# A grouped convolution block on eight cores: x laid out in DRAM by quarters of the channels

## The chip, the cores and the metric

The kernel runs as one program on all 8 cores of one Trainium2 chip; each core takes 4 of the 32 images and the cores exchange nothing. The metric is the device time of the slowest core in microseconds (us). A core's engines are named as in the profile: PE (matmul, with PEld for its weight loads), DVE (vector), ACT (scalar), POOL (GpSimd) and SP (sync, which here issues every DMA).

## What is computed

The input is a float32 tensor of 32 images of 56 x 56 pixels with 512 channels. A core's share of it is 25.69 MB, and so is its share of the output. Cut to what matters:

```python
h = group_conv1x1(x, w1, b1)                 # 512 -> 128 channels, 8 groups
h = relu(bn(h, bn1))
h = channel_shuffle(h, 8)
h = bn(bn(depthwise3x3(h, dw_w, dw_b), bn2), bn3)
h = bn(group_conv1x1(h, w2, b2), bn4)        # 128 -> 512 channels, 8 groups
return relu(x + h)
```

## The kernel before

Channels lie on the partitions, 128 at a time: the 512 channels are four quarters (`KC` = 4). A core's 4 images are cut into 18 chunks of rows (`CHUNKS`): the first two and the last two are 7 rows high (392 pixels), the other 14 are 14 rows high (784 pixels). All of x stays on chip in `x_sb`: a chunk begins at `place(c)` and holds, on each partition, the four quarters one after the other, `pixels(c)` floats each. The output overwrites x in the same place and is stored from there.

In DRAM the host has laid out a chunk partition by partition. Partition p's piece is contiguous: four quarters of 784 pixels of 4 bytes, 12544 bytes (6272 in a chunk of 7 rows). `dram` (L190) gives this view of a chunk, for loads and for stores, and `on_chip` (L195) the view in `x_sb`. A load (`load`, L229) moves one chunk in one DMA; a store (`store`, L237) moves two quarters of a chunk of 14 rows, or a whole chunk of 7 rows, so that all 32 stores have rows of 6272 bytes.

The work of a chunk runs over four engines. PE does the first convolution from `x_sb` (L471, `conv1`), once the chunk's load has landed; ACT applies bn1 and relu into `r_sb` (L317). The centre tap of the depthwise convolution starts `s_sb` (on ACT, L328, or on DVE, L402), and DVE adds the eight other taps (L414). ACT puts x plus a bias into PSUM (L338), PE adds the second convolution to it (L484), and ACT applies the last relu back into `x_sb` (L344); for the last chunk DVE does that (L450). The order on PE and ACT is written out in `TURNS`, in which the first convolution of a chunk runs some turns ahead (`LEADS`). Setting up the constants and a scaled copy of the second weights takes the first microseconds, partly in the part of `x_sb` that the last chunk fills later.

The order of the transfers is SP's program. It issues the constants (L239) and then the 18 loads in order, with at most three of them under way (`OUTSTANDING`: a load waits until the third before it has landed); the last load also waits until the scaled weights are copied out of its place. After the loads come the 32 stores in order of the chunks. The first six wait for one of the last four loads, the later ones for an earlier store: at most six under way, and two for stores 18 to 24 (`LEVELLED`). Each also waits until its quarters are finished (L236, or L234 for the last chunk). At the end SP waits for the last stores (L253).

Of the kernel before, what the change touches and what calls it, by code (L numbers as in the profile page):

```python
# [11 lines left out]
P = 128  # L12
IMAGES, H, W, C = 32, 56, 56, 512
# [3 lines left out]
KC = C // P  # L17
# [48 lines left out]
def pixels(c):  # L66

    return (CHUNKS[c][2] - CHUNKS[c][1]) * W


def first_pixel(c):
    return CHUNKS[c][0] * H * W + CHUNKS[c][1] * W


def place(c):
    return KC * first_pixel(c)
# [55 lines left out]
def build(nc, x, consts, out):  # L132
    ctx = ExitStack()
    with ctx:
# [3 lines left out]
        def sem(name):  # L138
            return ctx.enter_context(nc.semaphore(name))
# [24 lines left out]
        loaded = [sem(f"loaded{c}") for c in range(N_CHUNKS)]  # L164
# [25 lines left out]
        def dram(buf, c, lo=0, hi=KC):  # L190

            whole = buf[first_pixel(c) * C:(first_pixel(c) + pixels(c)) * C].rearrange("(p f) -> p f", p=P)
            return whole[:, lo * pixels(c):hi * pixels(c)]

        def on_chip(c, lo=0, hi=KC):  # L195
            return x_sb[:, place(c) + lo * pixels(c):place(c) + hi * pixels(c)]

# [28 lines left out]
        @block.sync  # L226
        def _(sp):
            def load(c):
                sp.dma_start(on_chip(c), dram(x, c)).then_inc(loaded[c], 16)  # L229

            def store(n):
                c, lo, hi = STORES[n]
                if c == N_CHUNKS - 1:
                    sp.wait_ge(last_out_ready, hi)  # L234
                else:
                    sp.wait_ge(out_ready, c * KC + hi)  # L236
                sp.dma_start(dram(out, c, lo, hi), on_chip(c, lo, hi)).then_inc(stored[n], 16)  # L237

            sp.dma_start(const_sb[:, :], consts).then_inc(consts_in, 16)  # L239
            for c in range(N_CHUNKS):  # L240
                if c >= OUTSTANDING:
                    sp.wait_ge(loaded[c - OUTSTANDING], 16)
                if c == N_CHUNKS - 1:
                    sp.wait_ge(w2_ready, 1)
                load(c)
            for n in range(len(STORES)):
                if n < STORES_BEHIND_LOADS:
                    sp.wait_ge(loaded[N_CHUNKS - 4 + min(n, 3)], 16)
                else:
                    sp.wait_ge(stored[n - (STORES_OUT_LEVELLED if n in LEVELLED else STORES_OUT)], 16)  # L250
                store(n)
            for n in range(len(STORES)):
                sp.wait_ge(stored[n], 16)  # L253
# [48 lines left out]
        def _(act):  # L302
# [28 lines left out]
            def seed(t, u):  # L331
                c, k = u // KC, u % KC
                if u == 0:
                    act.wait_ge(bias4_ready, 1)
                    act.wait_ge(banks_open, 2 * PAIRS)
                wait_for_pair(act, t)
                act.wait_ge(loaded[c], 16)
                nc.scalar.activation(pair(t), by_bank(on_chip(c, k, k + 1)), ACT.Identity,  # L338
                                     bias=bias4[:, k:k + 1]).then_inc(seeded, 1)
# [212 lines left out]
```

## Time and profile before

| | us |
|---|---|
| median of 3 runs | 158.87 |
| lowest and highest of them | 158.16, 159.12 |
| the profiled execution, its own time | 158.25 |
| its span, slowest of 8 cores (core 2) | 156.5 |
| spans of the other cores | 155.0 to 156.4 |

The profiled execution was timed like any other run; its span is what the profiler shows of the slowest core, from the first to the last instruction, and the time outside it is 1.75 us. All times in the rows below are microseconds from the start of the core's span. The DMA share is the mean busy share of the core's 16 DMA engines; since a packet counts whole in the slice in which it starts, a short stretch can show more than 1.

### The profile page before, as it was taken

What the parts mean: (1) busy time and instruction counts of PE and PEld (TensorE: products, weight loads), DVE (VectorE), ACT (ScalarE), POOL (GpSimd) and SP (SyncE); (2) the same over time, 40 slices, a digit from 0 to 9 for tenths busy, and PEclk for the clock granted to TensorE, in tenths of its full rate; (3) what the DMA queues carried; (4) which work ended last, traced back from release to release, by engine and by line L of the source; (5) the groups of instructions that cost most, each with busy time, mean ns of one, the idle gap of its engine ahead of it and who ended that gap; (6) DMA issues with size and microseconds to landing.
All of it is one profiled execution on the core that took longest, in us unless ns stands there. A gap on an engine that the chain in (4) does not pass through costs nothing.

```text
span 156.5 us, 1732 instructions; the slowest of 8 cores (155.0 to 156.5 us)
## 1 busy us (share of the span) xinstructions
PE 128.2 (82%) x528; PEld 53.9 (34%) x528; DVE 131.9 (84%) x172; ACT 127.1 (81%) x172; POOL 8.3 (5%) x30
## 2 busy tenths in 40 slices
PE   6371877979999999999999998999978869999300
PEld 2000322324434433434435342435433435533100
DVE  0639589999999999999999999999999999991400
ACT  3014379999999999999999999999998968999100
POOL 4286000000000000000000000000000000000000
PEclk9999999999999999999999999999999978999985
DMA  5999999999999999999999999999998795999994
GB/s 133 253 314 346 340 330 321 321 350 352 321 352 330 346 324 331 356 340 330 314 391 414 343 352 346 349 354 344 357 351 278 309 390 202 422 369 343 348 354 168
DMA packets 7353, 51.61 MB, mean 330 GB/s; under 512 B 816, under 2 KB 944, under 8 KB 5552
## 3 DMA queue, kind: packets, MB, share of 16 engines
q1 hardware_dynamic: 7344, 51.50, 95.4%
q8 instruction: 4, 0.07, 0.2%
q14 instruction: 5, 0.04, 0.1%
HBM read 25.81 MB, written 25.69 MB: 329 GB/s over the span
## 4 chain that ended last, share of the span: by engine, by line
DVE 54%; issue 16%; DMA 8%; PE 8%; ACT 6%; SPq 1%; DVEq 0%
DVE s_sb L414 52%; DMA x_sb<-x 8%; PE ps L484 6%; ACT ps L338 2%; DVE s_sb L402 2%; ACT x_sb L344 2%; PE ps L471 2%; ACT s_sb L328 1%; ACT r_sb L317 1%; SPq L229 1%; DVE x_sb L450 0%; SPq L239 0%; DVEq L421 0%
## 5 line engine op out<-in xcount | busy, mean ns | idle before, releaser
L414 DVE SCALAR_TENSOR_TENSOR s_sb<-r_sb,const_sb,s_sb 128x770 f32<-128x770 f32 (+7 forms) x144 | 123.2, 920 | 3.6 <-ACT r_sb L317 1.6
L484 PE MATMUL ps<-s_sb,w_sb 128*128 128x392 f32 x256 | 97.7, 518 | 8.8 <-DVE s_sb L414 4.2
L484 PEld LDWEIGHTS ps<-s_sb,w_sb 128*128 128x128 f32 x256 | 45.1, 192 | 61.4 <-ACT ps L338 22.6
L338 ACT ACTIVATE ps<-x_sb,work_sb 128x784 f32<-128x784 f32 (+1 forms) x72 | 64.8, 902 | 1.3 <-POOL work_sb L299 1.3
L344 ACT ACTIVATE x_sb<-ps 128x784 f32<-128x784 f32 (+1 forms) x68 | 53.7, 818 | 3.2 <-PE ps L484 3.2
L471 PE MATMUL ps<-x_sb,const_sb 128*32 128x392 f32 x256 | 27.5, 544 | 8.0 <-DMA x_sb<-x 8.0
L317 ACT ACTIVATE r_sb<-ps,work_sb 128x784 f32<-128x784 f32 (+1 forms) x18 | 17.5, 975 | 10.8 <-PE ps L471 10.8
L471 PEld LDWEIGHTS ps<-x_sb,const_sb 128*32 128x32 f32 x256 | 6.8, 114 | 26.1 <-issue 16.9
L328 ACT ACTIVATE s_sb<-r_sb,work_sb,const_sb 128x784 f32<-128x784 f32 (+1 forms) x11 | 11.4, 1035 | 0.1
L402 DVE TENSOR_SCALAR s_sb<-r_sb,const_sb,work_sb 128x784 f32<-128x784 f32 (+1 forms) x7 | 4.4, 625 | 3.2 <-ACT r_sb L317 3.2
L450 DVE TENSOR_SCALAR x_sb<-ps 128x392 f32<-128x392 f32 x4 | 2.3, 567 | 3.8 <-PE ps L484 3.8
L491 PE MATMUL ps<-s_sb 1*128 1x512 bf16 x8 | 3.6, 626 | 1.4 <-POOL s_sb L268 1.4
L374 DVE TENSOR_SCALAR sq_in<-const_sb 128x7 f32<-128x7 f32 x1 | 0.2, 171 | 3.7 <-DMA const_sb<-consts 3.7
L296 POOL TENSOR_SCALAR x_sb<-x_sb,work_sb 128x128 f32<-128x128 f32 x4 | 2.9, 741 | 0.1
L491 PEld LDWEIGHTS ps<-s_sb 1*128 1x128 bf16 x8 | 1.0, 136 | 3.0 <-issue 1.7
L304 ACT ACT_TABLE_LOAD x1 | 1.3, 1283 | 0.8 <-PEq L538 0.8
L293 POOL COPY x_sb<-const_sb 64x16 f32<-64x16 f32 x8 | 1.7, 215 | 0.5
L304 ACT ACTIVATE sq_out<-sq_in 128x7 f32<-128x7 f32 x1 | 0.2, 207 | 1.8 <-DVE sq_in L374 1.8
L461 PEld LDWEIGHTS ps<-x_sb 128*128 128x128 f32 x8 | 1.0, 197 | 1.3 <-issue 1.3
L461 PE MATMUL ps<-x_sb 128*128 128x128 f32 x8 | 1.2, 294 | 0.0
L308 ACT COPY w_sb<-ps 128x512 f32<-128x512 f32 x1 | 0.6, 563 | 0.0
L268 POOL MEMSET s_sb<- 1x512 bf16 x1 | 0.5, 514 | 0.3 <-POOLq L538 0.3
(29 smaller groups left out, 6.4 us busy)
## 6 DMA issues: line engine op xcount, KB each, us to landing
out<-x_sb SPq DMA_DIRECT2D x32, 784.0 KB, 11.1
x_sb<-x SPq DMA_DIRECT2D x14, 1568.0 KB, 14.2
x_sb<-x SPq DMA_DIRECT2D x4, 784.0 KB, 8.8
const_sb<-consts SPq DMA_DIRECT2D x1, 117.5 KB, 2.9
```

Of the source, the lines that this page charges most:

```text
L296: nc.gpsimd.tensor_scalar(diagonal[:, k], ident, scale4[:, k:k + 1], None, ALU.mult)\
L317: nc.scalar.activation(by_bank(r_rows(lo, hi)), pair(t), ACT.Relu, bias=bias1, scale=scale1).then_inc(r_ready, 1)
L328: nc.scalar.activation(s_rows(lo, hi), r_rows(lo, hi), ACT.Identity, bias=beta, scale=tap_column(0, 0)).then_inc(centred_act, 1)
L338: nc.scalar.activation(pair(t), by_bank(on_chip(c, k, k + 1)), ACT.Identity, bias=bias4[:, k:k + 1]).then_inc(seeded, 1)
L344: nc.scalar.activation(by_bank(on_chip(c, k, k + 1)), pair(t), ACT.Relu).then_inc(out_ready, 1)
L402: nc.vector.tensor_scalar(s_rows(lo, hi), r_rows(lo, hi), tap_column(0, 0), beta, ALU.mult, ALU.add).then_inc(centred_dve, 1)
L414: nc.vector.scalar_tensor_tensor(dst, rows(r_rows(lo + dr, hi + dr), dc), tap_column(dr, dc), dst, ALU.mult, ALU.add).then_inc(done, 1)
L450: nc.vector.tensor_scalar(by_bank(on_chip(N_CHUNKS - 1, k, k + 1)), pair(TURNS.index(("x", u))), 0.0, None, ALU.max).then_inc(last_out_rea ...
L461: last = nc.tensor.matmul(ps[:, 2 * (t % PAIRS), k * P:(k + 1) * P], w2_wide[:, k * P:(k + 1) * P], diagonal[:, k], start=(k == 0), stop=T ...
L471: last = nc.tensor.matmul(bank(t, h)[2 * MID * k:2 * MID * (k + 1)], w1_sb[:, k], x_sb[:, at:at + HALF], start=True, stop=True)
L484: last = nc.tensor.matmul(bank(t, h), w2_sb[:, k * P:(k + 1) * P], s_rows(top, top + HALF_ROWS), start=False, stop=True, skip_group_check= ...
L491: nc.tensor.matmul(ps[:, b], zeros[0:1, 0:P], zeros[:, :], start=True, stop=True).then_inc(banks_open, 1)
```

## The change

The host lays a chunk out by quarters: first the 128 partitions' pixels of the first quarter, then those of the second, and so on. A chunk of 14 rows in DRAM is then four blocks of 128 rows of 3136 bytes (1568 bytes for a chunk of 7 rows), and a partition's four rows lie 401,408 bytes apart (200,704). A load is still one DMA per chunk, now with three dimensions on both sides: 128 partitions, 4 quarters, and the pixels. The new function `dram_by_quarter` gives its view. In `x_sb` everything lies where it lay, and the stores and the output's layout are as before. No instruction is added, taken away or moved on any engine.

```diff
+        def dram_by_quarter(buf, c):
+
+            whole = buf[first_pixel(c) * C:(first_pixel(c) + pixels(c)) * C]
+            return whole.rearrange("(k p f) -> p k f", k=KC, p=P)
+
@@
             def load(c):
-                sp.dma_start(on_chip(c), dram(x, c)).then_inc(loaded[c], 16)
+                sp.dma_start(on_chip(c).rearrange("p (k f) -> p k f", k=KC), dram_by_quarter(x, c)).then_inc(loaded[c], 16)
@@
-        chunks = [x_cores[core, first_pixel(c):first_pixel(c) + pixels(c)].transpose(2, 1, 0).reshape(-1)
+        chunks = [x_cores[core, first_pixel(c):first_pixel(c) + pixels(c)].transpose(1, 2, 0).reshape(-1)
                   for c in range(N_CHUNKS)]
```

## Rows read from the trace of the kernel before

**Rows 1.** The page's head: busy time of each engine, and DMA by slice.

```profile
PE 128.2 (82%) x528; PEld 53.9 (34%) x528; DVE 131.9 (84%) x172; ACT 127.1 (81%) x172; POOL 8.3 (5%) x30
...
DMA  5999999999999999999999999999998795999994
```

**Rows 2.** The queue in use, whole span: packets, MB, share of 16 engines.

```profile
q1 hardware_dynamic: 7344, 51.50, 95.4%
```

**Rows 3.** Waits of SP's queue: us in total, times, longest us.

```profile
SPq L229 <- DMA x_sb<-x: 66.0, 15, 5.6
SPq L237 <- DMA out<-x_sb: 43.5, 19, 10.9
...
SPq L236 <- ACT x_sb L344: 3.8, 2, 3.0
SPq L234 <- DVE x_sb L450: 2.3, 1, 2.3
```

**Rows 4.** The chain that ended last, two pieces: start us, us, what.

```profile
2.17 12.91 DMA x_sb<-x
...
146.38 0.57 DVE x_sb L450
```

**Rows 5.** SP from 63.9: start, us, issue; below each, KB and us to landing.

```profile
63.96 0.33 SPq L229 DMA_DIRECT2D x_sb<-x  x1
...
x_sb<-x SPq DMA_DIRECT2D x1, 1568.0 KB, 14.2
...
68.43 0.33 SPq L229 DMA_DIRECT2D x_sb<-x  x1
...
x_sb<-x SPq DMA_DIRECT2D x1, 784.0 KB, 12.4
...
73.50 0.33 SPq L229 DMA_DIRECT2D x_sb<-x  x1
...
x_sb<-x SPq DMA_DIRECT2D x1, 784.0 KB, 9.3
...
147.02 0.33 SPq L237 DMA_DIRECT2D out<-x_sb  x1
...
out<-x_sb SPq DMA_DIRECT2D x1, 784.0 KB, 9.0
```

**Rows 6.** DMA in the window 124 to 128 us: packets, queue share, issues.

```profile
DMA packets 289, 1.61 MB, mean 403 GB/s; under 512 B 32, under 2 KB 32, under 8 KB 288
...
q1 hardware_dynamic: 288, 1.61, 97.7%
...
out<-x_sb SPq DMA_DIRECT2D x2, 784.0 KB, 5.9
```

**Rows 7.** Windows; last three columns: PE clock, DMA share, GB/s.

```profile
20.00:70.00 50.00, 46.48 (x220) 19.00 (x220) 49.46 (x55) 48.59 (x68) 0.00 (x0) 1.00 1.01 337
...
80.00:85.00 5.00, 5.00 (x27) 2.19 (x27) 4.89 (x7) 5.00 (x8) 0.00 (x0) 1.00 1.00 415
85.00:122.00 37.00, 34.25 (x142) 14.97 (x142) 36.51 (x41) 36.36 (x48) 0.00 (x0) 1.00 0.98 338
122.00:136.00 14.00, 12.13 (x33) 6.48 (x32) 13.82 (x19) 11.91 (x16) 0.00 (x0) 0.88 0.83 337
136.00:147.00 11.00, 9.78 (x26) 3.88 (x24) 6.96 (x13) 9.21 (x17) 0.00 (x0) 1.00 1.02 360
```

**Rows 8.** DMA in the window 20 to 70 us: packets and queue share.

```profile
DMA packets 1507, 16.87 MB, mean 337 GB/s; under 512 B 162, under 2 KB 162, under 8 KB 162
...
q1 hardware_dynamic: 1503, 16.82, 100.1%
```

**Rows 9.** Core 6, DMA from 2.2 to 2.5 us: the constants' rows of 940 bytes.

```profile
DMA packets 80, 0.06 MB, mean 204 GB/s; under 512 B 15, under 2 KB 80, under 8 KB 80
...
q1 hardware_dynamic: 80, 0.06, 62.2%
```

**Rows 10.** DMA in the window 82.8 to 110 us, stores alone.

```profile
DMA packets 1730, 9.67 MB, mean 355 GB/s; under 512 B 191, under 2 KB 191, under 8 KB 1728
```

## The prediction

> **What bounds the kernel now.** I read the page's head first, then the DMA lines by slice, then what the sync engine's queue waits for, then the chain that ended last, then windows over the stages. The head shows no engine above 84%, but the DMA line stands at nine tenths or more in nearly every slice and the one queue in use fills 95.4% of sixteen engines' span [rows 1, 2]. All transfers are issued by SP in program order, and its waits say who paces them: 66.0 us in 15 waits of a load for an earlier load, 43.5 us in 19 waits of a store for an earlier store, and only 3.8 + 2.3 us for ACT or DVE [rows 3]. So the program is a string of loads followed by a string of stores, each limited by transfers.
>
> The chain of waits looks different at first sight: it begins with 12.91 us of waiting for the first loads and then lies almost wholly on DVE, whose last instruction starts at 146.38 [rows 4]. But the last store, issued at 147.02, lands 9.0 us later, at 156.0 [rows 5], while a store with only one other beside it takes 5.9 us [rows 6]. So it queued for about 3.1 us behind other stores: DVE has that much slack, and the end is set by the transfers. The windows agree: from 136 to 147 us the DMA share is 1.02 at 360 GB/s [rows 7].
>
> The stretch to look at for this change is the load stretch. From 20 to 70 us the DMA share is 1.01 at 337 GB/s [rows 7]. At that rate the 25.69 MB of x need 76.2 us. What gives way there is not the engines alone. In 20 to 70 us there are 1503 packets of which 162 are short (semaphore writes and the like), so 1341 rows of 12544 bytes, in 100.1% of 16 x 50 us: 597 ns each [rows 8]. The engines' own pace is better. With two stores out, 256 rows of 6272 bytes took 97.7% of 16 x 4 us, 244 ns each, at 403 GB/s [rows 6]. The constants' load, on another core, gives a short row: 65 rows of 940 bytes in 62.2% of 16 x 0.3 us, 45.9 ns each at most [rows 9]. A line through these two is 37.2 ps per byte and 11 ns per row, an estimate from the two. By it a 12544-byte row would need 478 ns; the other 119 of the 597 ns are waiting for something that the cores' reads share. Where reads and writes mix, from 80 to 85 us, the same engines move 415 GB/s [rows 7], so that limit belongs to a stretch of reads alone.
>
> **The change part by part.** It adds and removes no instruction, wait or byte; the compute engines read the same x_sb addresses. Of a load's two patterns the source changes: rows of 784 pixels of one quarter, 3136 bytes, four per partition, where one row of 12544 bytes stood; in the four half-height chunks 1568 bytes instead of 6272. The partition stays the outermost dimension, so each of the 16 engines still gets 8 partitions.
>
> *Rows.* Before, an engine handles 18 loads x 8 = 144 rows of x; after, 576. The 432 more rows at 11 ns are 4.75 us per engine. This is the upper bound, if every one of them lengthens the stretch.
>
> *Cover.* A full chunk's partition then needs 4 x (11 + 116.7) = 511 ns of the engine's own time, still 86 ns below the 597 that the shared reads allow; a half chunk's 4 x (11 + 58.3) = 277 against 298, half of 597. If the 119 ns are a queue for a full path, all of the 4.75 us vanish in it: lower bound of this term 0. The cover is gone if the path gives more than 394 GB/s (597 : 511 times 337), as it does only in the mixed stretch.
>
> *Which value.* The nearest row is what half-length rows do now. The last full load is issued at 63.96 and lands after 14.2 us, at 78.2; the last two, with rows of 6272 bytes, are issued at 68.43 and 73.50 and land at 80.8 and 82.8 [rows 5]. That is 1.61 MB in 4.6 to 4.7 us, 342 to 349 GB/s against 337, though the full price of twice as many rows would be 11 in 597 ns, 1.8% slower. So I stand near the lower end. But the wait is a mean; some rows run at the engine's pace and pay in full. I take a quarter: +1.2 us.
>
> *Shared path.* Whether shorter rows change what the shared path itself delivers is not in the trace. Bounds: upwards, 355 GB/s would be a gain of 3.9 us (below); downwards 4.9 us (below). I take nothing and keep both ends.
>
> *SP.* A load occupies its queue 0.33 us now [rows 5]. Should four times the rows cost four times that, the first three issues would end some 3 us later than now, while the first load alone runs past 7 us; later, SP sits in waits of 66 us. Bounds 0 to 1 us, taken as 0.
>
> *What passes on.* A later end of the loads moves every store by as much: from 85 us on a store is issued when one lands, the thinner stretch of two stores at a time included (share 0.83, 337 GB/s, 122 to 136 us [rows 7]), and it catches up nothing, since its pace is that of landings. So the term goes to the end one for one. At the start, 24 rows per engine of the first three loads become 96, at most 0.8 us later for the first link of the chain [rows 4]. That shifts DVE's end, which has 3.1 us of slack: 0.
>
> Sum: 158.25 (the profiled execution: 156.5 of span and 1.75 around it) + 1.2 = 159.45. That execution lies 0.62 below the median of 158.87, against which I forecast: 160.1.
>
> **The rivals.**
>
> *The price in full.* The 119 ns are not a queue but stalls that come in series with the engine's own work, and each added row adds its 11 ns. For it speaks that engines are always occupied in the stretch [rows 8], so an engine that takes longer has no idle time to give; against it the two half loads [rows 5]. Place: the load stretch; it decides when the load rate falls towards 317 GB/s. Time: 158.87 + 4.75 = 163.6.
>
> *Ragged rows.* 12544 is 49 x 256, so every row began at a multiple of 256 bytes; 3136 is 49 x 64 and 1568 is 49 x 32, so in a full chunk 3 rows of 4 and in a half chunk 7 of 8 do not: 336 + 112 = 448 rows per engine. If a ragged start costs the shared path what a row costs an engine, 11 ns, nothing hides it, since that path is the limit: 4.9 us. With half of it on top of the forecast: 162.5. In today's trace every second 6272-byte row starts off such a boundary and the two half loads lose nothing visible, but 8 rows per engine are too few to tell. The Trainium skill, DMA: Bandwidth & Descriptors (How a descriptor splits into AXI transactions), says that reads go out in aligned pieces of 256 bytes and that the bytes of the first piece before a row's start are fetched for nothing. By it, on average 96 bytes are wasted per 3136, 3.1% of the load stretch or an estimated 2.3 us; no run here shows it yet.
>
> *Shorter rows share better.* An engine now stays 597 ns in one row; with the quarters it changes between four places 401,408 bytes apart within that time, and collisions between sixteen engines and the other cores get shorter. For it speaks that rows of 6272 bytes run faster than full ones in pure stretches: 355 GB/s as stores from 82.8 to 110 us [rows 10], and the half loads above; against it that stores are not reads, and that from 85 to 122 us they average 338 [rows 7]. At 355 the loads would take 72.4 us, 3.9 us less, and half of that less gives 156.9; the slack of DVE would let 3.1 us of it through. The Trainium skill, same page (iDMA fabric — 4 AXI ports for 8 engines, asymmetric across TPBs), lists about 702 GB/s for two cores that stream loads together in 4 KiB rows, 351 for each. The sum by it would be 25.69 MB in 73.2 us, 3.0 us less; this trace's 337 with longer rows lies below that figure.
>
> *It doesn't do what it says.* If the four blocks and not the partitions were spread over the engines, four would carry a load, at 6272 : 244 = 25.7 GB/s each, 103 in all, and the loads alone would take 250 us. The partition leads both patterns, so I hardly count it.
>
> **How the numbers follow.** The forecast has 0.45, with a range of its own from 158.6 to 161.3. The price in full has 0.20, ragged rows 0.13, better sharing 0.20, the wrong spread 0.02. A change of 1%, 1.6 us, is about what a measurement of this kernel can tell from none. Faster by more: 0.18, nearly all of better sharing. Within: 0.43, that is 0.41 of the forecast and 0.02 of sharing. Slower by more: 0.39, that is 0.20 + 0.13 + 0.02 and 0.04 of the forecast's upper end. The range runs from 156.3, which holds most of better sharing, to 163.8, which holds the price in full.
>
> **What would show it.** Right: the queue's packets rise from 7344 by 6912; the GB/s of 20 to 70 us fall from 337 to about 332; the last load lands near 84 instead of 82.8; stores keep their rates; DVE ends by 147.8. Wrong: load rates below 325 (full price or ragged starts, told apart by whether rows of equal length that start at multiples of 256 bytes run faster) or above 343 (better sharing); a load stretch that moves while the end doesn't, or store stretches that change, would break the step that passes the term on.

## The result and the profile after

The changed kernel takes 162.71 us (median of 10 runs, 162.28 to 163.40) against 158.79 for the first kernel beside it: a ratio of 1.0254, with a 95% interval of 1.0223 to 1.0286. It is slower by 4.0 us (0.0254 times 158.79), where I had forecast some 1.2. Its profiled execution took 163.04 us, with a span of 161.3 on core 6.

From the page: the engines, the DMA line by slice and the queue in use, to be held against [rows 1, 2].

```profile
PE 127.5 (79%) x528; PEld 54.0 (33%) x528; DVE 132.1 (82%) x172; ACT 127.0 (79%) x172; POOL 8.1 (5%) x30
...
DMA  3999999999999999999999999999999588999995
...
q1 hardware_dynamic: 14256, 51.50, 94.7%
```

The engines are busy for as long as before within 1 us. The packets rose from 7344 to 14256, by the 6912 that the added rows are. Next, what SP's queue waits for (us in total, times, longest us), against [rows 3].

```profile
SPq L234 <- DMA x_sb<-x: 70.0, 15, 5.7
SPq L242 <- DMA out<-x_sb: 43.1, 19, 10.8
...
SPq L239 <- DVE x_sb L455: 0.4, 1, 0.4
```

Loads wait 4.0 us longer for loads than before (66.0). Stores wait for stores as they did (43.5), and the wait for DVE has shrunk from 2.3 to 0.4 us: the time came in with the loads and moved the stores further behind the compute chain. The wait for ACT (3.8 us before) is gone from the list too. Windows over the stages show the same (the last two columns are DMA share and GB/s), against [rows 7].

```profile
20.00:70.00 50.00, 46.59 (x225) 19.66 (x222) 47.67 (x53) 48.10 (x66) 0.00 (x0) 1.00 0.99 322
...
90.00:118.00 28.00, 26.99 (x116) 11.66 (x115) 27.68 (x31) 28.00 (x37) 0.00 (x0) 1.00 1.02 347
...
122.00:136.00 14.00, 11.28 (x39) 5.79 (x39) 13.82 (x18) 13.08 (x18) 0.00 (x0) 1.00 0.76 297
...
136.00:147.00 11.00, 10.81 (x30) 5.09 (x30) 8.26 (x16) 10.29 (x19) 0.00 (x0) 1.00 1.00 359
```

The load stretch fell from 337 to 322 GB/s, below the 325 that the prediction had named as a sign of the full price or of ragged starts. Two store stretches run at 347 and 359, as before (350 and 360 in the same windows). Between 122 and 136 us the rate is lower, 297 in place of 337, because the stores reach their stage of two under way later and the window cuts another part of it: from the landing of the 18th store to that of the 25th, the mean of the eight cores is 15.5 us, after 16.1 before. Last, SP's issue of the last load and of the last store, each with KB and us to landing, against [rows 5].

```profile
78.20 0.37 SPq L234 DMA_DIRECT2D x_sb<-x  x1
...
x_sb<-x SPq DMA_DIRECT2D x1, 784.0 KB, 9.7
...
148.20 0.76 SPq L242 DMA_DIRECT2D out<-x_sb  x1
...
out<-x_sb SPq DMA_DIRECT2D x1, 784.0 KB, 12.6
```

The last load lands at 87.9 instead of 82.8 (5.1 us later, on another core), the last store at 160.8 instead of 156.0. On the mean of the eight cores the last load lands 4.7 us later (82.6 before, 87.3 after) and the last store 4.0 us later. That last store now spends 12.6 us between issue and landing, 3.6 more than before: compute was ready for it 1.2 us later on this core than on the one shown before, and 1.5 us later on the mean, so the end is not set by compute.

### The profile page after: what moved, and what is told of

It reads as the page before. It is cut to its first block, busy times and chain, and to the rows that moved or that the text cites. A ratio compares the mean times of both kernels' runs of the same rounds, so it can differ in the third digit from the quotient of the medians.

```text
span 161.3 us, 1732 instructions; the slowest of 8 cores (158.6 to 161.3 us)
## 1 busy us (share of the span) xinstructions
PE 127.5 (79%) x528; PEld 54.0 (33%) x528; DVE 132.1 (82%) x172; ACT 127.0 (79%) x172; POOL 8.1 (5%) x30
## 2 busy tenths in 40 slices
DMA packets 14265, 51.61 MB, mean 320 GB/s; under 512 B 816, under 2 KB 2992, under 8 KB 14256
## 3 DMA queue, kind: packets, MB, share of 16 engines
q1 hardware_dynamic: 14256, 51.50, 94.7%
## 4 chain that ended last, share of the span: by engine, by line
DVE 56%; issue 15%; DMA 9%; PE 6%; ACT 4%; SPq 1%; DVEq 0%
DVE s_sb L419 53%; DMA x_sb<-x 9%; PE ps L489 4%; DVE s_sb L407 2%; PE ps L476 2%; ACT x_sb L349 1%; ACT ps L343 1%; ACT s_sb L333 1%; ACT r_sb L322 1%; SPq L234 1%; DVE x_sb L455 0%; SPq L244 0%; DVEq L426 0%
## 5 line engine op out<-in xcount | busy, mean ns | idle before, releaser
L489 PE MATMUL ps<-s_sb,w_sb 128*128 128x392 f32 x256 | 96.2, 511 | 8.5 <-DVE s_sb L419 5.0
L489 PEld LDWEIGHTS ps<-s_sb,w_sb 128*128 128x128 f32 x256 | 44.5, 189 | 60.4 <-ACT ps L343 21.3
L476 PE MATMUL ps<-x_sb,const_sb 128*32 128x392 f32 x256 | 27.5, 544 | 10.1 <-DMA x_sb<-x 10.1
L466 PEld LDWEIGHTS ps<-x_sb 128*128 128x128 f32 x8 | 1.8, 328 | 1.3 <-issue 1.3
L466 PE MATMUL ps<-x_sb 128*128 128x128 f32 x8 | 2.0, 430 | 0.0
## 6 DMA issues: line engine op xcount, KB each, us to landing
x_sb<-x SPq DMA_DIRECT2D x4, 784.0 KB, 10.1
```

What stands on the lines that cost most here:

```text
L466: last = nc.tensor.matmul(ps[:, 2 * (t % PAIRS), k * P:(k + 1) * P], w2_wide[:, k * P:(k + 1) * P], diagonal[:, k], start=(k == 0), stop=T ...
L476: last = nc.tensor.matmul(bank(t, h)[2 * MID * k:2 * MID * (k + 1)], w1_sb[:, k], x_sb[:, at:at + HALF], start=True, stop=True)
L489: last = nc.tensor.matmul(bank(t, h), w2_sb[:, k * P:(k + 1) * P], s_rows(top, top + HALF_ROWS), start=False, stop=True, skip_group_check= ...
```

## The experiments

Three theories were to be told apart. *Price per row*: every row costs its engine a fixed time in series, wherever it lies. *Ragged starts*: the rows that begin off a 256-byte boundary cost. *Far places*: the jumps between four blocks cost. Each experiment ran beside the first kernel; extra times are the ratio less one, times the first kernel's median beside it. The diffs are excerpts: the host's order of the data, which follows the views, is left out.

**More and fewer rows.** Two rows of 6272 bytes per partition instead of four (in the half chunks two of 3136), and eight of 1568 (784). `ROWS` takes the place of `KC` in the view; the host's order follows.

```diff
-            return whole.rearrange("(k p f) -> p k f", k=KC, p=P)
+            return whole.rearrange("(k p f) -> p k f", k=ROWS, p=P)
```

> Two rows of 6272 bytes per partition (3136 in the half chunks), in two blocks: 288 rows per engine, 144 more than the first kernel. Price per row: 158.8 + 1.6 = 160.4 us. Places far apart, if one change of place per partition is enough: 162 or more. Ragged starts (every second row): 159.5 to 160.5.

> Eight rows of 1568 bytes per partition in place of four of 3136 (784 in the half chunks), in eight blocks: 1152 rows per engine, 1008 more than the first kernel. Price per row at 11 ns in series: 158.8 + 11.1 = about 170 us, load rate from 20 to 70 us about 300 GB/s. A wait that hides rows as long as the engine's own pace (8 x 69 = 554 ns) stays under 597: no worse than the changed kernel, about 163. Ragged starts (7 of 8 rows off the grid, twice as many): about 167.

Two rows: 159.87 us against 158.42, ratio 1.0092 (1.0070 to 1.0115). Eight: 167.9, ratio 1.0597 (1.0568 to 1.0625). With the changed kernel that makes extra times of 1.46, 4.03 and 9.46 us for 144, 432 and 1008 added rows per engine: 10.1, 9.3 and 9.4 ns per row. The price is proportional to the number of rows. These runs don't tell rows from ragged starts, since each added row is also one more that begins off a 256-byte boundary (16 rows per engine do in the first kernel; 160, 448 and 1024 do here). The windows from 20 to 70 us, of two rows and of eight, give the rates between which the changed kernel's 322 lies:

```profile
20.00:70.00 50.00, 47.19 (x219) 18.87 (x217) 47.91 (x53) 47.04 (x66) 0.00 (x0) 1.00 1.00 334
```

```profile
20.00:70.00 50.00, 47.20 (x212) 19.22 (x204) 46.36 (x52) 46.12 (x64) 0.00 (x0) 1.00 0.99 300
```

From a rate comes the time of 12544 bytes on one engine: 16 x 12544 / 337 is 596 ns for one row, and 601, 623 and 669 ns for two, four and eight. Less the engine's own pace by the line of the prediction (478, 489, 511 and 554 ns), 118, 112, 112 and 115 ns are left. The wait that I had taken for a cover stays about the same, however long the engine itself needs.

These are means. The traces also hold the time of every single row; over all cores from 20 to 70 us, the loads' rows took:

| bytes of a row | kernel | most frequent time, ns | share of rows within 3 ns of it | mean, ns |
|---|---|---|---|---|
| 12544 | first | 469 | 55% | 593 |
| 6272 | two rows | 239 | 73% | 300 |
| 3136 | changed | 124 | 86% | 153 |
| 1568 | eight rows | 66 | 92% | 82 |

The most frequent times lie on a line of 36.7 ps per byte and 9 ns per row, close to the estimate of the prediction. So most rows of the load stretch do not wait at all, and the wait is that of a minority. What the mean has above the most frequent time is, per 12544 bytes, 124, 122, 117 and 132 ns: shorter rows do not shorten that wait. And a row that does not wait has nothing to hide 9 ns in: 432 of them are 3.9 us, and 4.0 were measured.

**On the boundary, far and near.** Two kernels with the changed kernel's rows, but in DRAM at a pitch of 3328 bytes (1792 in the half chunks), so that every row begins at a multiple of 256. In the first the rows lie in four blocks, in the second one behind the other, partition by partition.

```diff
+            whole = buf[x_start(c):x_start(c + 1)].rearrange("(k p f) -> p k f", k=KC, p=P)
+            return whole[:, :, 0:pixels(c)]
```

> Quarters as in the changed kernel, but every row of x in DRAM begins at a multiple of 256 bytes (row pitch 3328 and 1792 bytes, the gaps are not loaded). Price per row (about 11 ns for each of the 432 added rows, wherever it lies): as the changed kernel, 162.7 us, rows of 3136 bytes again at about 153 ns on the mean, 322 GB/s from 20 to 70 us. Ragged starts: most of the loss goes, 159 to 160.5 us, 330 GB/s or more. Places far apart: as the changed kernel, 162.7 us.

> Four rows per partition as in the changed kernel, but lying one behind the other in DRAM, partition by partition as before, at a pitch of 3328 and 1792 bytes. Price per row: 162.7 us. Ragged starts: 159 to 160.5 us, as the run with far rows on the grid. Places far apart: 158.8 to 160 us, while far rows on the grid stay at 162.7.

Far: 162.43, ratio 1.0257 (1.0231 to 1.0283). Near: 162.07, ratio 1.0246 (1.0217 to 1.0276). Both are where the changed kernel is, within their intervals, at 323 and 321 GB/s. Neither the boundary nor the distance is what the quarters pay for. In both, rows also have a gap behind them, which could have cost what the boundary gave back; the single rows speak against that. In the changed kernel 86% of the rows of 3136 bytes take 124 ns within 3 ns, though only a quarter of them begin on the boundary, and with every row on the boundary the most frequent time is 124 ns again, for 85% of them.

**Long rows off the boundary.** The first kernel, with 64 bytes of gap behind each partition's piece.

```diff
+def x_pitch(c):
+    return KC * pixels(c) + 16
```

> The first kernel with its one long row per partition, but with 64 bytes of gap behind each row in DRAM, so that three of four rows of 12544 bytes begin off the 256-byte grid; no row is added. Price per row: no change, 158.4 us. Ragged starts at up to 11 ns each: up to 1.2 us more, 159.6.

158.76 against 157.94, ratio 1.0050 (1.0030 to 1.0069): 0.8 us, between the two expectations. This kernel does lose a little: 108 of 144 rows begin off the boundary, 92 more than in the first kernel, and 0.8 us would be 9 ns for each of these. But its rows take as long as before (469 ns most often, 594 on the mean), and the run changes two things at once, the starts and the gaps. With the quarters, putting the rows on the boundary gave nothing back that the measurement can tell. Which of the two costs the 0.8 us, and how, stays open.

**More loads under way.** The changed kernel with `OUTSTANDING = 6`.

> The changed kernel with up to six loads under way in place of three. If the rows' price came from engines that run out of queued rows between loads, the rate from 20 to 70 us rises from 322 towards 337 GB/s and the time falls to 159 or 160. If the price is per row: 162.5, and 322 GB/s.

162.10 against 157.94, ratio 1.0255 (1.0232 to 1.0279), at 323 GB/s. SP could not get all six under way: from the fifth load on, an issue took between 0.9 and 10.5 us in place of 0.4, and in the middle of the stretch four loads were under way while the fifth was being issued. That is still more than three, and the rate did not rise: the engines did not lack queued rows.

**The first nine, the last nine.** Quarters for half of the chunks, 216 added rows each time; the other half as in the first kernel.

```diff
-                sp.dma_start(on_chip(c).rearrange("p (k f) -> p k f", k=KC), dram_by_quarter(x, c)).then_inc(loaded[c], 16)
+                if c < 9:
+                    sp.dma_start(on_chip(c).rearrange("p (k f) -> p k f", k=KC),
+                                 dram_by_quarter(x, c)).then_inc(loaded[c], 16)
+                else:
+                    sp.dma_start(on_chip(c), dram(x, c)).then_inc(loaded[c], 16)
```

> Quarters only for the first nine chunks (two of 7 rows and seven of 14), the later nine as in the first kernel: 216 more rows per engine instead of 432. Price per row of about 9.4 ns, passed on one for one: 2.0 us more than the first kernel, near 160.2. If the end were set by the compute chain that the first chunks feed: all of the 4 us, 162.3.

> Quarters only for the last nine chunks: again 216 more rows per engine. Price per row passed on one for one: 2.0 us, the same as with the first nine. If the first chunks carried the loss: 0 to 0.5 us.

First nine: 160.90 against 158.71, ratio 1.0140 (1.0123 to 1.0157), 2.2 us. Last nine: 161.26, ratio 1.0170 (1.0141 to 1.0199), 2.7 us. Half of the rows cost a little more than half of the 4.0, and it does not matter whether the compute chain starts on those chunks: the term reaches the end through the string of transfers. Within the first of these kernels the rate changes where the rows do:

```profile
20.00:45.00 25.00, 22.01 (x116) 9.74 (x120) 23.27 (x27) 23.50 (x35) 0.00 (x0) 1.00 0.98 318
52.00:70.00 18.00, 17.55 (x71) 7.31 (x70) 17.82 (x21) 18.00 (x24) 0.00 (x0) 1.00 1.00 338
```

Up to 45 us it loads quarters, at 318 GB/s; from 52 us long rows, at 338.

**Reads and writes side by side.** I had read the 415 GB/s between 80 and 85 us [rows 7] as a sign that the wait belongs to reads alone. So the first and the changed kernel were run with stores issued among the loads, one behind each load from the seventh on; the loop of the other stores, not shown, begins behind these:

```diff
                 load(c)
+                if c >= FIRST_MIXED:
+                    store(c - FIRST_MIXED)
```

> The first kernel with long rows, but from the seventh load on SP issues one store behind each load, so that reads and writes share a longer stretch; each later store waits only for its quarters and for the sixth store before. If the wait of about 117 ns per 12544 bytes belongs to reads (or writes) going out together on all cores, the mixed stretch runs at about 400 GB/s, the transfers stop setting the end, and the compute chain does: DVE's end near 147 us of span plus one store of 4 to 6 us, so 152 to 154 us. If it belongs to each transfer whatever goes beside it: about 158.

> The changed kernel with the same interleaving of stores. If the price of the added rows reaches the end only because the string of transfers sets it, it disappears here: within 0.7 us of the mixed kernel with long rows. If the price also comes in through the chunks that the compute chain waits for: 1.5 us or more above it.

Long rows: 163.41 against 157.94, ratio 1.0323 (1.0296 to 1.0349). Quarters: 165.81, ratio 1.0489 (1.0446 to 1.0532). The expectation of 152 to 154 failed wholly, and the other one, about 158, was too low as well. The windows of the kernel with long rows show it:

```profile
20.00:70.00 50.00, 43.11 (x195) 18.18 (x195) 49.00 (x54) 43.00 (x60) 0.00 (x0) 0.93 1.01 326
70.00:100.00 30.00, 29.56 (x129) 12.66 (x128) 29.65 (x34) 30.00 (x39) 0.00 (x0) 1.00 1.00 326
122.00:136.00 14.00, 13.47 (x43) 5.77 (x41) 13.83 (x18) 14.00 (x19) 0.00 (x0) 1.00 0.62 254
```

A mixed stretch runs at 326 GB/s, no faster than loads alone; the 415 belong to the few us in which the string changes over. The single rows show where the wait went: from 60 to 80 us, on all cores, the stores' rows of 6272 bytes took 239 ns on the mean, their engine's own pace, and the loads' rows of 12544 bytes 685, 92 more than in the first kernel. So in this stretch the loads bear the whole wait, and it grows. The DMA share of 0.62 from 122 to 136 us shows transfers lost there too. With stores among them, the quarters cost 2.4 us more than the long rows: 2.4 of the 4.0 us of the price stay here.

**Shorter rows for the stores.** The first kernel with the output by quarters, 320 more rows per engine on the way out.

```diff
-                sp.dma_start(dram(out, c, lo, hi), on_chip(c, lo, hi)).then_inc(stored[n], 16)
+                sp.dma_start(dram_by_quarter(out, c, lo, hi),
+                             on_chip(c, lo, hi).rearrange("p (k f) -> p k f", k=hi - lo)).then_inc(stored[n], 16)
```

> Loads as in the first kernel; the output lies in DRAM by quarters, so that a store has rows of 3136 bytes (1568 in the half chunks) in place of 6272: 576 rows of stores per engine instead of 256, 320 more. Price per row for writes as for reads: 320 x 9.4 ns = 3.0 us, 161.2. If only reads pay: 158.2.

160.09 against 158.71, ratio 1.0095 (1.0080 to 1.0111): 1.5 us, 4.7 ns per row, half of what reads pay. Its windows with six stores under way and with two:

```profile
82.80:110.00 27.20, 26.35 (x112) 11.73 (x108) 26.99 (x30) 27.20 (x36) 0.00 (x0) 1.00 1.04 352
122.00:136.00 14.00, 11.27 (x35) 5.97 (x34) 13.83 (x19) 13.18 (x19) 0.00 (x0) 1.00 0.79 297
```

Where six are under way the rate is 352 GB/s against 355 with twice as long rows [rows 10]: there a cover exists and hides the rows. From the 6th store's landing to the 18th's it takes 26.8 us on the mean of the cores in both kernels. Here the single rows look unlike those of the loads: from 92 to 110 us only a fifth of the first kernel's rows run within 3 ns of 239 ns, the others wait, and with rows of 3136 bytes the wait shrinks (from 103 to 93 ns per 12544 bytes). With two under way the window's rate falls from 337 [rows 7] to 297. The window alone proves little, since the changed kernel has 297 there with the old stores; but from the 18th store's landing to the 25th's it takes 16.9 us against 16.1 (15.5 in the changed kernel), so 0.8 of the 1.4 us by which the string of stores is longer come in there.

**Longer rows for the stores.** The first kernel with one store per chunk, 112 rows per engine fewer.

```diff
-    return [(0, KC // 2), (KC // 2, KC)] if pixels(c) == 2 * HALF else [(0, KC)]
+    return [(0, KC)]
-STORES_BEHIND_LOADS = 6
-STORES_OUT = 6
-LEVELLED, STORES_OUT_LEVELLED = range(18, 25), 2
+STORES_BEHIND_LOADS = 4
+STORES_OUT = 3
+LEVELLED, STORES_OUT_LEVELLED = range(10, 14), 2
```

> The first kernel with a store for a whole chunk, so that its rows are 12544 bytes long: 18 stores, 112 rows per engine fewer; three under way in place of six, and two for chunks 10 to 13. Price per row: 1.05 us less, about 157.2, if the later start of each store costs nothing; if the rows' length didn't matter: 158.2 or more.

158.68 against 158.71, ratio 1.0005 (0.9989 to 1.0022): no difference. That fits a store stretch in which the rows are hidden, but does not show it, since the run also changes how many stores are under way. No kernel of these beats the first one.

## Why the prediction was wrong

*The step that failed* is the cover: "a quarter, +1.2 us" of a full price of 4.75 us. The price per row was nearly right: 11 ns by the line through two rows, 9 by the single rows, 9.3 to 10.1 measured from end to end. What was wrong is that a wait of 119 ns beside every 12544 bytes would take it in. From one to eight rows the engine's own pace grew by 76 ns and the wait stayed between 112 and 118. In the load stretch it adds to the engine's work. The prediction's remark that the wait is a mean, and that some rows run at the engine's pace and pay in full, pointed the right way, but the quarter made of it rested on the half loads alone. Already in the first kernel 55% of the rows had no wait. The rival that I gave 0.20, the price in full, forecast 163.6; measured are 162.71.

*The reason I gave for the choice* was the last two loads, with rows of 6272 bytes, at 342 to 349 GB/s [rows 5]. That was no test. A half load has 8 rows per engine where rows of 12544 bytes would need 4, so the two of them add 8 x 11 ns = 0.09 us to 4.6, while their rate is read from landings known to 0.1 us and runs into the changeover at 80 to 85 us, which runs at 415 whatever the rows. The first kernel's DMA lines from 80 to 84 us show the changeover; 33 of the packets are short ones.

```profile
DMA packets 299, 1.67 MB, mean 417 GB/s; under 512 B 33, under 2 KB 33, under 8 KB 299
...
q1 hardware_dynamic: 299, 1.67, 100.2%
```

That is 266 rows of 6272 bytes in 100.2% of 16 x 4 us, 241 ns each: no wait is left there. Over all cores the rows of 6272 bytes took 310 ns on the mean from 76 to 78 us and 239 from 80 to 84. So the half loads first waited like the long rows, and their rate rose when the wait ended. The expected price of 1.8% was smaller than what the stretch does anyway.

*Shared path.* Taking nothing for it was right within what the runs can tell. Ragged starts were a rival with 0.13; with rows on the boundary the quarters are as slow. The Trainium skill's rule on reads in aligned pieces (DMA: Bandwidth & Descriptors, How a descriptor splits into AXI transactions) had led to an estimate of 2.3 us for them, which the two kernels on the boundary don't show. The long rows off it lost 0.8 us, with a cause that stays open. Better sharing, 0.20, fell: shorter rows were slower at every length, and with rows of 3136 bytes on the boundary the cores got 321 and 323 GB/s. The Trainium skill's 702 GB/s for two cores that load together in rows of 4 KiB (same page, iDMA fabric — 4 AXI ports for 8 engines, asymmetric across TPBs), 351 for each, are above the 337 that the load stretch reached here with rows of 12544 bytes.

*What passes on.* Nearly one for one, as stated: on the mean of the cores the loads end 4.7 us later and the stores 4.0, and the first nine and the last nine chunks cost 2.2 and 2.7 us. The sign that DVE ends by 147.8 was missed: it ends at 148.1 on core 6 and at 148.7 on the mean of the cores, 1.5 us later than before. The limit on the first link of the chain was a little too low: on core 6 the first wait grew from 14.27 to 15.25 us, 1.0 instead of 0.8 at most. As forecast it cost nothing: that core's last store is issued at 148.28 before and at 148.20 after, and on all cores the stores behind the last load take no longer than before (72.2 us on the mean, 72.8 before).

*SP.* A load's issue rose from 0.33 to 0.37 us for the last one, not fourfold; nothing hung on it. The three-dimensional transfer used the engines as expected: every packet of the added rows is there, and none of the compute engines' work moved.

What the wait of some 115 ns in the load stretch is, why it ends in the changeover, and why most rows wait with six stores under way and most do not in the loads, stays open: no run took the wait itself away.

## What to carry to other kernels

Count the rows that each DMA engine handles, take the price of one from two row lengths in the trace, and, in a stretch that sets the end, charge it in full for loads. A mean time per row above the engine's own pace is not yet a cover: where the trace holds single rows, see first how many of them wait at all; a run with another number of rows then tells a wait that shrinks from one that stays. Rates read off single transfers beside a change of stage say little about effects of 2%.

## What the runs showed of the hardware

A DMA engine's row took 9 ns and 36.7 ps per byte when it did not wait, from 1568 to 12544 bytes. Reads and writes differed: twice as many rows cost the loads at every number tried (334, 322, 300 GB/s for two, four and eight rows per partition), but the stores hardly anything with six under way (352 against 355 GB/s); with two under way their stage took 16.9 us against 16.1. Putting reads and writes side by side for 70 us did not raise the rate (326 GB/s): from 60 to 80 us the stores' rows ran without a wait (239 ns) and the loads' waited longer (685 against 593 ns). A changeover of a few us runs at 415, with no wait on either. Where a row begins, and how far from the last one, made no measurable difference for rows of 3136 bytes.
